# Mixing with a held matrix, a bias per partition and eight transposes, in a fused attention and FFN kernel

### Which function is being tuned?

```python
h = gelu(embedding @ W0 + b0, approximate=False)
h = gelu(h @ W1 + b1, approximate=False)
att = softmax(h @ W2 + b2, axis=-1)                    # 64 x 8
agg_w = einsum('bk,koi->boi', att, weight[..., 0])     # a 32 x 32 matrix per sample
agg_b = att @ bias_k                                   # a bias per sample and token
out = einsum('boi,bih->boh', agg_w, x) + agg_b[:, :, None]

x = x + attention(out)
x = x + ffn(conv(x))
```

### What was edited?

Mixing used the tokens' features as the held operand (128 columns of the mixing matrix streamed past each), and gave features by tokens. Now it holds the mixing matrix and streams 512 features, which gives tokens by features; ScalarE adds the bias, which is then one number per partition, and writes the result to `tmp`; TensorE transposes it back in eight 128x128 blocks, placed after the second attention product; ScalarE and VectorE split the transposed result (GpSimd did the low part before). The spreading of the biases at the start (four products on GpSimd, four matmuls against a matrix of ones, four copies) becomes one matmul with 16 columns and one copy. In the rounds of the loop VectorE's last two softmax pieces (a transposition and a low part) stand ahead of the output residual that they followed. ScalarE waits once for the low parts of the last weights before the loop, as `tmp` held those weights.

```diff
 # start, GpSimd
-            pool.wait_ge(mixs_dve, 10)
-            for c in range(4):
-                pool.tensor_tensor(
-                    aggb[:, c * DIM:(c + 1) * DIM].rearrange("p (q n) -> p q n", q=4),
-                    attd[:, 4 * c:4 * c + 4].unsqueeze(2).to_broadcast((P, 4, P)),
-                    st("bank_bias").unsqueeze(1).to_broadcast((P, 4, P)), ALU.mult).then_inc(agg_outer, 1)
-                if c == 0:
-                    pool.wait_ge(keep_in, 16)
-                    mix_diag(0)
+            pool.wait_ge(keep_in, 16)
+            mix_diag(0)
...
 # TensorE
-            def agg_part(c):
...
-                pe.matmul(sc[c % 2], ones, aggb[:, c * DIM:(c + 1) * DIM], start=True, stop=True).then_inc(agg_mm, 1)
+            def agg():
+                pe.wait_ge(mixs_dve, 10)
+                pe.matmul(sc[1][:, 0:NB4], st("bank_bias"), attd[:], start=True, stop=True).then_inc(agg_mm, 1)
 
             def mix(g):
...
-                for k in range(2):
-                    for t in range(2 * k, 2 * k + 2):
-                        for q in range(NQ):
-                            at = (t % 2) * GT + q * P
-                            xs = [x_of(g)[:, s, q * DIM + t * P:q * DIM + (t + 1) * P] for s in (HI, LO)]
-                            ms = [mixd[:, s, q].rearrange("p a b -> p (a b)") for s in (HI, LO)]
-                            mm = split_mm(feat[k][:, at:at + P], xs[HI], xs[LO], ms[HI], ms[LO], True, True)
-                    mm.then_inc(c1_mm, 1)
+                for q in range(NQ):
+                    ms = [mixd[:, s, q].rearrange("p a b -> p (a b)") for s in (HI, LO)]
+                    xs = [x_of(g)[:, s, q * DIM:(q + 1) * DIM] for s in (HI, LO)]
+                    split_mm(feat[q], ms[HI], ms[LO], xs[HI], xs[LO], True, True).then_inc(c1_mm, 1)
+
+            def c1_transpose(g):
+                for q in range(NQ):
+                    pe.wait_ge(c1_t, NQ * g + q + 1)
+                    for t in range(PH):
+                        mm = pe.transpose(feat[q][:, t * P:(t + 1) * P], tmp[:, q, t * P:(t + 1) * P], kp("ident"))
+                    mm.then_inc(c1_tr, 1)
...
-            agg_part(0)
+            agg()
             mix(0)
+            c1_transpose(0)
             kv(0)
             queries(0)
-            for c in range(1, 4):
-                agg_part(c)
...
                 attend(b, 1)
+                c1_transpose(g)
                 out_proj(b, 0)
                 out_proj(b, 1)
                 kv(g)
...
 # ScalarE
+            def c1_bias(g):
+
+                for q in range(NQ):
+                    act.wait_ge(c1_mm, NQ * g + q + 1)
+                    act.activation(tmp[:, q, :], feat[q], ACT.Identity,
+                                   bias=agg_bias[:, bass.ds(NQ * g + q, 1)]).then_inc(c1_t, 1)
...
                 o_split(b, 0)
+                c1_bias(g)
                 o_split(b, 1)
                 c1_split(g)
...
-            for c in range(1, 4):
-                aggb_copy(c)
...
+            act.wait_ge(wu_lo, NW - LAST_LO)
 
             with act.Fori(1, GROUPS - 1) as g:
                 front_and_back(g)
...
 # VectorE
+            dve.wait_ge(agg_mm, 1)
+            dve.tensor_copy(agg_bias[:], sc[1][:, 0:NB4]).then_inc(agg_done, 1)
...
                 o_rest(b, 0)
-                c1_bias(g, False)
                 o_rest(b, 1)
+                c1_rest(g)
                 attn_residual(b, 0)
...
                 s_total(g, 3)
+                s_transpose(g, 2, False)
                 out_residual(b, 0)
-                s_transpose(g, 2, False)
                 probs_rest(g, 2)
                 s_transpose(g, 3, False)
+                probs_rest(g, 3)
                 out_residual(b, 1)
-                probs_rest(g, 3)
...
 # GpSimd, in every round
-                c1_split(g)
                 v_spread(g)
```

More of the change, by code:

```diff
@@ L88, in build @@
         soft = sb("soft", [P, 5, DIM])
-        aggb = sb("aggb", [P, TOK])
+        agg_bias = sb("agg_bias", [P, BATCH // 4])
+        hmlp = sb("hmlp", [P, 2, BATCH])
+        diag_att = sb("diag_att", [P, BATCH // 4 * MIX])
         ctxb = sb("ctxb", [P, BATCH])
@@ L105, in build @@
         keep_bank = sb("keep_bank", [P, SEQ * MIX])
-        hmlp = aggb[:, 0:2 * BATCH].rearrange("p (a b) -> p a b", a=2)
-        diag_att = aggb[:, DIM:DIM + BATCH // 4 * MIX]
         start = soft[:, 3:5, :].rearrange("p a b -> p (a b)")
@@ L148, in o_part, with c1_part, c1_view @@
             return o_of(b)[64 * half:64 * half + 64, s, :, q * P:(q + 1) * P].rearrange("p h (s b) -> p h s b", b=4)
+        def c1_part(s, q):
+            return c1_y[:, s, :, q * P:(q + 1) * P]
+        def c1_view(q):
+            return feat[q].rearrange("p (t n) -> p t n", t=PH)
         def yt_view(q):
@@ L189, in build @@
         ctx_mm, ctx_done = sem("ctx_mm"), sem("ctx_done")
-        agg_outer, agg_mm, agg_done = sem("agg_outer"), sem("agg_mm"), sem("agg_done")
+        agg_mm, agg_done = sem("agg_mm"), sem("agg_done")
         mix_prod, mix_red, mix_split, mix_ready = (sem("mix_prod"), sem("mix_red"), sem("mix_split"),
@@ L193, in build @@
         x_hi, x_lo = sem("x_hi"), sem("x_lo")
-        c1_mm, c1_t, c1_hi, c1_lo = sem("c1_mm"), sem("c1_t"), sem("c1_hi"), sem("c1_lo")
+        c1_mm, c1_t, c1_tr, c1_hi, c1_lo = sem("c1_mm"), sem("c1_t"), sem("c1_tr"), sem("c1_hi"), sem("c1_lo")
         kv_mm, kv_t, kv_hi, kv_lo, v_tr, v_ready = (sem("kv_mm"), sem("kv_t"), sem("kv_hi"), sem("kv_lo"),
@@ L382, in _ @@
             warm(2)
-            def agg_part(c):
-                pe.wait_ge(agg_outer, c + 1)
-                if c == 0:
[L387 to L390, removed]
-                pe.matmul(sc[c % 2], ones, aggb[:, c * DIM:(c + 1) * DIM], start=True, stop=True).then_inc(agg_mm, 1)
+            def agg():
+                pe.wait_ge(mixs_dve, 10)
+                pe.matmul(sc[1][:, 0:NB4], st("bank_bias"), attd[:], start=True, stop=True).then_inc(agg_mm, 1)
             def mix(g):
@@ L410, in kv @@
                 pe.wait_ge(kvc_lo, 1)
+                pe.wait_ge(c1_hi, NQ * (g + 1))
+                pe.wait_ge(c1_lo, NQ * (g + 1))
                 for t in range(PH):
-                    if t % 2 == 0:
-                        pe.wait_ge(c1_hi, 2 * g + t // 2 + 1)
-                        pe.wait_ge(c1_lo, 2 * g + t // 2 + 1)
                     ws = [wkv[:, s, t].rearrange("p r n -> p (r n)") for s in (HI, LO)]
@@ L540, in lora_up @@
                             mm.then_inc(out_mm, 1)
-            agg_part(0)
+            agg()
             mix(0)
+            c1_transpose(0)
             kv(0)
             queries(0)
-            for c in range(1, 4):
-                agg_part(c)
             pe.wait_ge(zeroed, 3)
-            pe.wait_ge(agg_done, 4)
+            pe.wait_ge(agg_done, 1)
+            pe.wait_ge(ctx_done, 1)
             for p in range(PAIRS):
@@ L620, in x_split @@
                 copy(x_of(g)[:, HI, :], xin[:]).then_inc(x_hi, 1)
-            def aggb_copy(c):
-                act.wait_ge(agg_mm, c + 1)
-                copy(aggb[:, c * DIM:(c + 1) * DIM], sc[c % 2]).then_inc(agg_done, 1)
+            def c1_bias(g):
[3 more added lines that the diff above has]
+                                   bias=agg_bias[:, bass.ds(NQ * g + q, 1)]).then_inc(c1_t, 1)
             def c1_split(g):
[L627 to L630, removed]
+                for q in range(NQ):
+                    act.wait_ge(c1_tr, NQ * g + q + 1)
+                    copy(c1_part(HI, q), c1_view(q)).then_inc(c1_hi, 1)
             def kv_split(g):
@@ L751, in _ @@
             x_split(1)
-            aggb_copy(0)
             split_weight(6)
+            act.wait_ge(agg_done, 1)
+            act.wait_ge(kvc_lo, 1)
+            c1_bias(0)
             c1_split(0)
@@ L756, in _ @@
                 split_weight(n)
-            act.wait_ge(agg_outer, 4)
             kv_split(0)
@@ L835, in mix_diag @@
                     ALU.mult).then_inc(mix_ready, 1)
[L837 to L841, removed]
             def v_spread(g):
@@ L1005, in _ @@
             dve.wait_ge(bank_kept, 1)
-            dve.tensor_tensor(diag_att.rearrange("p (q k) -> p q k", k=MIX), mix_att[:],
+            dve.tensor_tensor(diag_att[:].rearrange("p (q k) -> p q k", k=MIX), mix_att[:],
                               st("kdiag").unsqueeze(1).to_broadcast((P, NB4, MIX)), mult).then_inc(mixs_dve, 1)
             dve.wait_ge(mixs_dve, 9)
-            dve.tensor_reduce(attd[:], diag_att.rearrange("p (q k) -> p q k", k=MIX), AX.X, add)\
+            dve.tensor_reduce(attd[:], diag_att[:].rearrange("p (q k) -> p q k", k=MIX), AX.X, add)\
                .then_inc(mixs_dve, 1)
+            dve.wait_ge(agg_mm, 1)
+            dve.tensor_copy(agg_bias[:], sc[1][:, 0:NB4]).then_inc(agg_done, 1)
             for q in range(NQ):
@@ L1021, in _, with c1_rest @@
                 split_weight(n)
[L1023 to L1032, removed]
+            def c1_rest(g):
```

(5 more changed lines are left out.)

### What does the profiler show before the change?

One profiled execution on the slowest core, in us unless ns is written; L12 is line 12 of the kernel. 1 busy time (PEld: TensorE's weight loads), 2 busy tenths in 40 slices (PEclk: granted clock), 3 DMA queues, 4 the chain that ended last, 5 costly groups with the idle time before them and its releaser, 6 DMA issues.

```text
span 419.0 us, 6661 instructions
## 1 busy us (share of the span) xinstructions
PE 381.1 (91%) x2298; PEld 334.8 (80%) x2298; DVE 295.5 (71%) x506; ACT 144.4 (34%) x263; POOL 184.3 (44%) x156
## 2 busy tenths in 40 slices
PE   2759956999999999999999999999999999979996
PEld 1557845988898888987898889888899789877685
DVE  1895776579846976598658984697659864995343
ACT  3624632234423332423332442333243233233300
POOL 6573795129341762159213933186216821440000
PEclk9968988999999999999999999999999999989999
DMA  8333301310232004300231023201430034000301
GB/s 278 122 125 106 122 29 36 109 56 1 102 107 70 2 37 123 115 0 25 100 100 50 0 100 110 66 0 53 122 100 0 25 102 127 24 2 25 125 2 50
DMA packets 23934, 29.82 MB, mean 71 GB/s; under 512 B 2544, under 2 KB 12784, under 8 KB 23920
## 3 DMA queue, kind: packets, MB, share of 16 engines
q1 hardware_dynamic: 23360, 28.31, 20.8%
q10 hardware_dynamic: 560, 1.32, 0.9%
HBM read 19.13 MB, written 8.39 MB: 66 GB/s over the span
## 4 chain that ended last, share of the span: by engine, by line
PE 52%; DVE 29%; issue 8%; ACT 5%; DMA 3%; POOL 2%; DVEq 0%; ACTq 0%; SPq 0%
PE rows L351 7%; PE rows L353 6%; PE rows L352 6%; PE feat L353 6%; PE feat L351 6%; PE feat L352 6%; DVE soft L1066 4%; DVE ssum L1076 3%; DVE smx L1071 3%; PE aux L351 3%; DVE soft L1089 3%; PE aux L353 3%; PE aux L352 3%; ACT o_h L608 2%; DMA keep<-in_keep 2%
## 5 line engine op out<-in xcount | busy, mean ns | idle before, releaser
L860 POOL TENSOR_TENSOR soft<-soft,smx 128x512 f32<-128x512 f32 x32 | 34.1, 1066 | 85.6 <-DVE smx L1071 84.7
L871 POOL TENSOR_TENSOR soft<-soft,srec 128x512 f32<-128x512 f32 x32 | 36.2, 1134 | 2.1 <-DVE srec L1078 2.1
L351 PE MATMUL feat<-c_y,wd 128*128 128x256 f32 x128 | 36.7, 287 | 0.0
L351 PE MATMUL feat<-c_y,wq 128*128 128x256 f32 x128 | 36.5, 285 | 0.0
L353 PE MATMUL feat<-c_y,wq 128*128 128x256 f32 x128 | 36.3, 284 | 0.0
L352 PE MATMUL feat<-c_y,wq 128*128 128x256 f32 x128 | 36.3, 283 | 0.0
L642 ACT ACTIVATE soft<-soft 128x512 f32<-128x512 f32 x32 | 20.1, 628 | 46.8 <-POOL soft L860 46.8
L352 PE MATMUL feat<-c_y,wd 128*128 128x256 f32 x128 | 36.2, 282 | 0.0
L353 PE MATMUL feat<-c_y,wd 128*128 128x256 f32 x128 | 36.0, 281 | 0.0
L801 POOL TENSOR_TENSOR c_y<-tmp,c_y 128x512 fp32r<-128x512 f32 x14 | 17.7, 1289 | 41.2 <-ACT c_y L608 41.2
L847 POOL TENSOR_TENSOR vdiag<-tmp,keep 128x1024 fp32r<-128x1024 f32 x8 | 16.0, 2005 | 44.7 <-DVE tmp L1040 44.7
(11 more groups left out here) (204 smaller groups left out, 1212.3 us busy)
## 6 DMA issues: line engine op xcount, KB each, us to landing
xin<-swap SPq DMA_DIRECT2D x16, 256.0 KB, 2.7
xin<-in_x SPq DMA_DIRECT2D x7, 512.0 KB, 3.2
x<-in_x SPq DMA_DIRECT2D x14, 256.0 KB, 2.4
swap<-x SPq DMA_DIRECT2D x14, 256.0 KB, 2.3
out<-x SPq DMA_DIRECT2D x14, 256.0 KB, 2.0
kdiag<-soft SPq DMA_DIRECT2D x64, 32.0 KB, 2.0
staging<-in_wq SPq DMA_DIRECT2D x3, 256.0 KB, 8.0
staging<-in_wo SPq DMA_DIRECT2D x3, 256.0 KB, 2.4
```

The lines of the kernel that those rows point to most:

```text
L351: pe.matmul(out, a_hi, b_hi, start=first, stop=False)
L860: pool.tensor_tensor(s, s, smx[:, p, :].unsqueeze(2).to_broadcast((P, 2 * HC, SEQ)), ALU.subtract).then_inc(s_sub, 1)
L871: pool.tensor_tensor(s, s, srec[:, p, :].unsqueeze(2).to_broadcast((P, 2 * HC, SEQ)), ALU.mult).then_inc(s_norm, 1)
```

### How long did it take before?

| | |
|---|---|
| time, median of 3 runs | 420.67 us (419.7 to 420.75) |
| profiled execution, its time and span | 420.83 us, 419.0 us |
| busy: TensorE (PE) | 381.1 us, 91% of the span |
| busy: VectorE (DVE) | 295.5 us, 71% |
| busy: GpSimd (POOL) | 184.3 us, 44% |
| busy: ScalarE (ACT) | 144.4 us, 34% |
| chain that ended last | PE 52%, DVE 29%, issue 8%, ACT 5%, DMA 3%, POOL 2% |

### What did the forecast say?

TensorE's own work and two short waits around the second attention product were taken to bound the loop. Six rounds gain 3.6 us; at the start 1 us gained and 1 us back: 417.0 us, range 413.5 to 420.3.

### Did it help?

The edit saved 1.5% of the run time.

The kernel after took 413.78 us at the median (413.58 to 415.17) beside 420.71 us of the kernel before on the same chip: a ratio of 0.985, with a 95% interval of 0.982 to 0.988, so 6.9 us faster. The prediction was 417.0 us, 3.7 us faster, with a range of 413.5 to 420.3. The profiled execution of the kernel after took 413.72 us.

A forecast was written before the change was run, and what follows sets the result against it.

The forecast's parts named there:

- six wide matmuls: Mixing in the loop: six matmuls of 512 columns at 0.237 us each, 1.4 us, where mixing took 2.8 us.
- the shorter mixing counts only if VectorE's new order has the next attention product ready sooner: Second attention product: needed 1.4 us sooner; VectorE's order takes a 0.68 us wait and a 0.69 us residual out, about 1.3 us.
- The feared loss: Transposes wait for ScalarE's attention output copy before the output projection; 1 us late in all seven rounds loses about 3 us, 423.5 us.
- The price of the transposes: TensorE in each round: eight transposes cost at most 1.2 us, as four take 0.60 from first start to last end.
- The forecast of 0.6 us a round: Loop: work falls by 0.2 us and about 0.4 us of waiting is filled; six rounds mix, 3.6 us.
- the wait that they fill: TensorE behind the second attention product: about 0.4 us of waiting for the attention residues, filled by the transposes.
- the six broadcast matmuls that went away: Start: 2.90 us of matmuls go away, but key transfers still hold the first scores, so 1 us gained.
- The 1 us that the start was to give back: Start: ScalarE waits for the last weight residues, then adds the bias; transposes hold the first output projection: 1 us lost.

### Why the forecast had the direction and the range, and missed the size

The measured gain has one main cause: in each of six rounds TensorE's mixing fell from 2.80 to 1.42 us, and VectorE's reordered softmax pieces had the next attention product ready 1.4 us sooner, so that no wait took the place of the shorter mixing. The eight transposes gave back 0.79 us and also filled most of a 0.3 us wait. That is 0.89 us in the round looked at, 0.84 on average (44.31 against 45.15), 5.06 of the 7.1 us by which the span of the profiled execution fell. The rest came at the start, and more than half of that hangs on the clock of one product. So it was in part chance how near the time came to the lower end of the range, 413.5 us: the same kernel took 415.92 us when it was measured again.

**Mixing from 2.8 to 1.4 us.** The forecast priced six wide matmuls by the output projection's, 0.237 us each. Right: six matmuls of 512 columns took 1.42 us where 24 of 128 columns had taken 2.80 with a short wait. The Trainium skill, page "Perfetto Trace Analysis", section "Matmuls", says that larger matmuls are more efficient than smaller ones when possible; the trace agrees, with 0.237 us for each of 512 columns and about 0.11 us for each of 128.

**Order and mixing need each other.** The forecast said that the shorter mixing counts only if VectorE's new order has the next attention product ready sooner, by about 1.3 us; it came 1.38 us sooner. Right, and shown both ways. With VectorE's old order put back in the new kernel, TensorE sat idle 1.26 us behind the mixing in each round, a round took 45.60 us, and the kernel 422.83 us, slower than before (ratio 1.005, 1.002 to 1.009). With the new order alone in the old kernel a round took 44.89 us and the kernel 418.71 us (0.995). So the new mixing with its transposes, without the order, costs 0.45 us a round, the order alone brings 0.27, and both together bring 0.84. The feared loss, transposes that hold up the output projection in each round, did not come in the loop: they started without a wait, 1.50 us after the second attention product. (Its price was also added up loosely: seven rounds at 1 us, less the 3.6 us gained, are 3.4 us lost, or 424.1 us, and not 423.5.)

**The price of the transposes.** This term was mis-sized, and it is the main miss in the loop: eight transposes were put at no more than 1.2 us, and counted at that, twice the 0.60 us of a row of four, which runs from the first start to the last end. From start to next start the same four took 0.35 us in the trace of the kernel before, so the price to be had there was 0.7 us for eight. In the loop they took 0.79 us from their start to the next start. The forecast of 0.6 us a round, 3.6 us in all, is short of 5.06 by 1.5 us. The transposes alone, 0.4 us in each of six rounds, were 2.4 us too dear; against that, the wait that they fill was 0.3 us and not 0.4, and the round gained 0.84 us on average where these terms give 0.89.

**The start: a sum near the mark in one execution, mostly by other terms than those named, and off by 2.2 us in another.** The forecast credited 1 us to the six broadcast matmuls that went away, and set 1 us against it for ScalarE. The credit is what the trace of the kernel before bears out, where the last broadcast copy held the first scores about 1.1 us past the keys by an estimate from its rows. It did not come in this size: the stretch from the first queries to the first scores fell by 0.3 to 0.4 us, as the key transfers were there 9.6 to 9.7 us after the first query matmul, and no longer about 8.8. And with 2.83 us of such matmuls and their copies put back in the kernel after, it took 414.36 us, the same as without within the interval, and the first scores still waited 0.84 us for the key transfers. What came sooner was the key product itself, 6.2 to 6.3 us after mixing instead of 7.8, although transposes now lie between. The first group's bias had stood in VectorE's queue behind the splits of five weights; on ScalarE the last thing that it waits for is the matmuls. Put back on VectorE, it made TensorE wait 2.19 us and the stretch take 8.56 us, and the kernel 418.74 us (0.994); of the 2.8 to 5.0 us that this is slower, 2.3 to 2.4 are this stretch, and the cause of the rest is open.

The 1 us that the start was to give back was there: from the first attention product to the first output projection 10.5 us instead of 8.47, for ScalarE's wait for the last weights and the transposes behind it, and up to the next key product, where the projections had made up a part, 16.90 instead of 15.68, so 1.2 us. Moving that wait behind ScalarE's first copies took 1.24 us off the stretch up to the projection and 0.82 off that up to the key product; by its times (414.34 beside 415.92 us, overlapping intervals) that kernel can't be told from the kernel after.

**The clock at the start.** Not in the forecast. In the profile with a span of 411.9 us the first key product ran at a granted clock of 1.00 and took 1.50 us; in a second profile of the same kernel, with 414.3 us, it ran at 0.50 and took 2.70, as in the profile of the kernel before. TensorE had been busy 4.68 of the 6.20 us before it in the first, and 4.79 of 6.30 in the second, but the clock was not alike. In the first it had fallen to 0.50 at 19.0 us, while TensorE stood idle ahead of the mixing, and was back at 1.00 from 25.9, ahead of the product. In the second it fell at 21.4 and came back only at 31.6, behind the product. What tipped it is left open. Of the 2.3 us by which the two profiles differ at the key product of the next group, 1.2 are this product and 0.66 lie ahead of the first mixing. The kernel after was measured at 413.78 us (0.985, 0.982 to 0.988) and, later, at 415.92 us (0.987, 0.984 to 0.990). What the loop gains is the same in both its profiles (six rounds in 265.84 and 265.86 us); what the start gains was 2.2 us in one profile, 1.2 of them by the clock, and nothing in the other. That the kernel before never has its first key product at the higher clock is not shown. The Trainium skill, page "TensorE: Matmul & The Clock Gate", section "What's actually happening", says that the point at which the clock rises varies from run to run of the same kernel; these two profiles agree with it, with rises at 25.9 and 31.6 us.

### What carries over to other kernels?

A shorter stage on the busiest engine pays only if what the next stage waits for comes sooner as well: read when that input is ready, and try each half alone, since here one half alone was a loss of 0.45 us a round. Price a batch of pipelined instructions from start to next start, not from first start to last end. Before crediting work that goes away, look at what its consumer would wait for next in the new kernel, and not in the old one alone.

### What did the runs show of the hardware?

- The mixing's products in 24 matmuls of 128 columns took 2.64 us without a wait behind them, and in six of 512 columns 1.42: a stream four times as long took a little over twice the time per matmul.
- Eight transposes of 128x128 in 32 bits took 0.79 us at a granted clock of 1.00, and 1.62 us in the start's stretch at 0.50 (63.64 to 65.26 us).
- The same kernel's spans were 411.9 and 414.3 us, with the granted clock at one product of the start at 1.00 and at 0.50; its 12 matmuls took 1.50 and 2.70 us.
